# Attention rows kept in divided form, norm weight applied at the attention output, squares taken from PSUM, Newton steps on GpSimd

### What does this kernel compute?

```
x  = query_input                                     # (2, 4096, 2048) f32
n  = layernorm(x)                                    # (x - mean) / sqrt(var + 1e-5)
q  = (rms_norm(n, norm_query_w) @ W_in.T).reshape(B, S, 16, 128) @ W_q.T
k, v = patterns @ W_k.T, patterns @ W_v.T            # 16 heads, 1024 patterns, 128 wide
o  = softmax(sigmoid(beta) * q @ k.T) @ v            # per head
x  = x + rms_norm(o.flat, norm_retrieved_w) + n      # rms_norm over all 2048 columns
m  = layernorm(x)
x  = x + ((silu(m @ Wg * sg) * (m @ Wu * su)) @ Wd) * sd     # Wg, Wu, Wd int8, 8192 inner
```

### What does the change do?

- The second residual sum is kept divided by its scale c = 1 + r of the first layer norm: one VectorE pass over 1024 columns gives A x ratio + x, in place of two passes over 512 columns each. The scale c comes back in the down stage, by a ScalarE pass over each residual tile.
- The norm weight `wr` is multiplied in when the attention output leaves PSUM: two VectorE instructions of 128x128 in place of one of 128x256.
- The squares for the RMS norm are taken from that PSUM bank, one ScalarE instruction of 128x128 with a row sum per head and tile, four to a slot; they wait for the two VectorE instructions. The passes over 1024 columns of `A` go.
- The Newton steps for tiles 4 to 7 and for half 0's second norm, and the first norm's scaling of tiles 4 to 7, run on GpSimd.
- `rows_g` is placed by fixed steps. The load of `wr` is issued earlier; weights 2 and 3 are issued behind pattern 2, and the rows 4 to 7 wait for weight 2 or 3 in place of 1.

```diff
+        t_wr = s_wr.dma(sp, wr, wr_d)
         pool.wait(t_x[0])
         load_pat(0)
         load_w(0)
         pool.wait(t_x[3])
         load_pat(1)
         load_w(1)
-        load_w(2)
-        load_w(3)
...
+            ops = [op(lambda En: En.tensor_scalar(dst.bitcast(I32), src.bitcast(I32), -0.5, 1597463007.0,
+                                                  ALU.mult, ALU.add), dve)]
+            if eng is dve:
+                ya, yb = nwa[:, 0:n], nwb[:, 0:n]
+                for _ in range(3):
+                    ops += [op(lambda En: En.tensor_tensor(ya, dst, dst, ALU.mult)),
+                            op(lambda En: En.scalar_tensor_tensor(yb, ya, -0.5, src, ALU.mult, ALU.mult)),
+                            op(lambda En: En.scalar_tensor_tensor(dst, yb, 1.5, dst, ALU.add, ALU.mult))]
+            else:
+                ya, yb = npa[:, 0:n], npb[:, 0:n]
+                for _ in range(3):
+                    ops += [op(lambda En: En.tensor_tensor(ya, dst, dst, ALU.mult)),
+                            op(lambda En: En.tensor_tensor(yb, ya, src, ALU.mult)),
+                            op(lambda En: En.tensor_scalar(ya, yb, -0.5, 1.5, ALU.mult, ALU.add)),
+                            op(lambda En: En.tensor_tensor(dst, ya, dst, ALU.mult))]
...
+        def ln_more(j, n):
+            t = dve.tick(lambda En: En.reciprocal(ic2[:, j:j + n], c13[:, j:j + n, 2]), *t_c1[j:j + n])
+            t_ic2[j // 4] = dve.tick(lambda En: En.scalar_tensor_tensor(e2[:, j:j + n], ic2[:, j:j + n], EPS_LN,
+                                                                  ic2[:, j:j + n], ALU.mult, ALU.mult), t)
+
...
         def ln_apply(j, t_nb):
             r, c = r1[:, 2 * j:2 * j + 2], c1[:, 4 * j:4 * j + 4]
+            if j >= 4:
+                t_nqs[j] = pool.tick(lambda En: En.tensor_scalar(ns[j % 2], xb[j % 4], r[:, 1:2], c[:, 0:1],
+                                                                 ALU.mult, ALU.add), t_nb, t_x[j], nsfree[j % 2])
+                return
             t_nqs[j] = act.tick(lambda En: En.activation(ns[j % 2], xb[j % 4], AF.Identity, bias=c[:, 0:1],
                                                          scale=r[:, 1:2]), t_nb, t_x[j], nsfree[j % 2])
...
-            jobs = {}
+            jobs = {(1, 1): [lambda: ln_more(0, 4)]}
...
+                    run_all(newton(d, u, 4, tk[jj], pool))
                 else:
-                    run_all(tk["ops"][5:])
                     t = tk[jj][0]
                     for j in (jj, jj + 1):
                         tk[j] = ln_cols(j, t)
+                    if jj == 6:
+                        ln_more(4, 4)
             for jj, s in ((4, 3), (6, 6)):
                 at(s, 0, lambda jj=jj: nw(jj, 0))
-                at(s, 1, lambda jj=jj: nw(jj, 1))
+                at(s, 2, lambda jj=jj: nw(jj, 1))
             for j, s, p in ((4, 3, 2), (5, 3, 3), (6, 6, 3), (7, 7, 1)):
                 at(s, p, lambda j=j: ln_apply(j, tk[j]))
             for j, k0, s, p in ((4, 0, 4, 2), (4, 8, 4, 3), (5, 0, 5, 2), (5, 8, 6, 2),
...
             if c == 3:
                 pat_done[n] = t
                 load_pat(n + 2)
+                if n == 0:
+                    load_w(2)
+                    load_w(3)
             if eng is act:
...
                 i0 = 4 * (s % 4) + j - 1
                 r = rs[:, i0:i0 + 2]
                 t = dve.tick(lambda En: En.reciprocal(r, u3[:, :, 128]), t)
-                t = dve.tick(lambda En: En.tensor_tensor(A3[:, j0:j0 + 2, h * 128:(h + 1) * 128], u3[:, :, 0:128],
-                                                         r.unsqueeze(2).to_broadcast([128, 2, 128]), ALU.mult),
-                             t, *(t_nqs if hf else t_nqs[:4]))
+                hs = slice(h * 128, (h + 1) * 128)
+                dve.wait(t, t_wr, *(t_nqs if hf else t_nqs[:4]))
+                for i in range(2):
+                    ta = dve.tick(lambda En, i=i: En.scalar_tensor_tensor(
+                        A3[:, j0 + i, hs], u3[:, i, 0:128], r[:, i:i + 1], wr[:, hs], ALU.mult, ALU.mult))
+                t_A[hf] = ta
+                for i in range(2):
+                    t = act.tick(lambda En, i=i: En.activation(junk, u3[:, i, 0:128], AF.Square, scale=r[:, i:i + 1],
+                                                               accum_out=ssq3[:, j0 + i, h:h + 1]), ta, t_junk[0])
+                    t_junk[0] = t
                 bank_free[b] = [t]
-                t_A[hf] = t
+                t_sq[hf] = t
 
...
-        def squares(j, c, *toks):
-            n = 1024
-            t = act.tick(lambda En: En.activation(ns[j % 2][:, 0:n], A3[:, j, c * n:(c + 1) * n], AF.Square,
-                                                  accum_out=ssq[:, 2 * j + c:2 * j + c + 1]), nsfree[j % 2], *toks)
-            nsfree[j % 2] = t
-            t_ssq[(j, c)] = t
-
-        t_ssq = {}
 
...
-        def rows_g(hf, banks):
+        def rows_g(hf, banks, eng):
 
             j0 = hf * 4
...
 
             def mean():
-                t_rq[0] = dve.tick(lambda En: En.tensor_tensor(m, s2[:, :, 0], s2[:, :, 1], ALU.add),
-                                   *[t_ssq[(j, c)] for j in js for c in (0, 1)])
-                t_rq[0] = dve.tick(lambda En: En.tensor_scalar(m, m, 1.0 / E, EPS_RMS, ALU.mult, ALU.add), t_rq[0])
-
-            nw = newton(q, m, 4, t_rq)
-            steps += [[mean] + nw[:5], nw[5:]]
-
-            def scaled(j, hh):
-                cs = slice(hh * 512, (hh + 1) * 512)
-                tok["t3"] = dve.tick(lambda En: En.scalar_tensor_tensor(
-                    t3, A3[:, j, cs], rq[:, j:j + 1], wr[:, cs], ALU.mult, ALU.mult),
-                    t_rq[0], t_wr, tok.get("t3"))
+                t = t_sq[hf]
+                for n in (8, 4, 2):
+                    t = dve.tick(lambda En, n=n: En.tensor_tensor(s3[:, :, 0:n], s3[:, :, 0:n], s3[:, :, n:2 * n],
+                                                                  ALU.add), t)
+                t = dve.tick(lambda En: En.tensor_tensor(m, s3[:, :, 0], s3[:, :, 1], ALU.add), t)
+                t_rq[0] = dve.tick(lambda En: En.tensor_scalar(m, m, 1.0 / E, EPS_RMS, ALU.mult, ALU.add), t)
+
+            def ratio():
+                t_rq[0] = dve.tick(lambda En: En.tensor_tensor(q, q, ic2[:, j0:j0 + 4], ALU.mult), t_rq[0], t_ic2[hf])
+
+            at(0, mean, *newton(q, m, 4, t_rq, eng))
+            at(3, ratio)
 
             def summed(j, hh):
-                x, c = xg[j % 3], c1[:, 4 * j:4 * j + 4]
-                cs = slice(hh * 512, (hh + 1) * 512)
-                tok["t3"] = dve.tick(lambda En: En.scalar_tensor_tensor(
-                    x[:, cs], x[:, cs], c[:, 2:3], t3, ALU.mult, ALU.add), t_x[j], t_c1[j], tok["t3"])
-                tok[(j, hh)] = tok["t3"]
-                if hh == 3:
-                    t_spill[j] = s_spill[j].dma(sp, x1sp_d[j], x, tok["t3"])
-
...
+                dve.wait(tok[(j, hh)])
+                for i in (2 * hh, 2 * hh + 1):
+                    t = dve.tick(lambda En, i=i: En.bn_stats(st[:, i * 6:(i + 1) * 6], x[:, i * 512:(i + 1) * 512]))
+                if hh == 1:
+                    t = dve.tick(lambda En: En.bn_aggr(mv, st), t)
+                    tok[j] = [dve.tick(lambda En: En.tensor_scalar(u, mv[:, 1:2], e2[:, j:j + 1], None, ALU.add), t)]
+
+            def root(j):
+                run_all(newton(r2[:, j:j + 1], u1[:, 2 * j:2 * j + 1], 1, tok[j], eng))
+
+            def shift(j):
+                mv = mv2[:, 2 * j:2 * j + 2]
+                tok[j][0] = dve.tick(lambda En: En.scalar_tensor_tensor(
+                    n2[:, j:j + 1], mv[:, 0:1], -1.0, r2[:, j:j + 1], ALU.mult, ALU.mult), tok[j][0])
...
             for i, j in enumerate(js):
-                at = base + 4 * (i + 2) + 1 if i < 3 else len(steps) + 1
-                while len(steps) < at + 5:
-                    steps.append([])
-                if hf == 0:
-                    steps[at].append(lambda j=j: squares(j + 4, 1, t_A[1]))
-                steps[at].append(lambda j=j: x1n(j))
-                for k, k0 in ((3, 0), (4, 8)):
-                    steps[at + k].append(lambda j=j, k0=k0: x1T_part(hf, j, k0, banks[(k0 // 8) % len(banks)]))
-            while not steps[-1]:
-                steps.pop()
-            return steps
+                p0 = 4 + 6 * i
+                for k, f in enumerate((summed, summed, stats, stats)):
+                    at(p0 + (0, 2, 3, 5)[k], lambda f=f, j=j, k=k: f(j, k % 2))
+                at(p0 + 5, lambda j=j: root(j))
+                at(p0 + 8, lambda j=j: shift(j))
+                at(p0 + 9, lambda j=j: x1n(j))
+                for k, k0 in ((11, 0), (13, 8)):
+                    at(p0 + k, lambda j=j, k0=k0: x1T_part(hf, j, k0, banks[(k0 // 8) % len(banks)]))
+            return sorted(plan, key=lambda e: e[0])
...
         first_rows()
         for j in range(4, NT):
-            t_x[j] = s_x[j % 4].dma(sp, xb[j % 4], x_d[j], t_nqs[j - 4], t_w[1])
-        t_wr = s_wr.dma(sp, wr, wr_d)
```

(131 more changed lines are left out.)

### What did one profiled run look like?

One profiled execution on the slowest core, in us unless ns is written; L12 is line 12 of the kernel. 1 busy time (PEld: TensorE's weight loads), 2 busy tenths in 40 slices (PEclk: granted clock), 3 DMA queues, 4 the chain that ended last, 5 costly groups with the idle time before them and its releaser, 6 DMA issues.

```text
span 1679.8 us, 20054 instructions; the slowest of 8 cores (1672.8 to 1679.8 us)
## 1 busy us (share of the span) xinstructions
PE 1595.2 (95%) x8190; PEld 765.9 (46%) x8353; DVE 347.1 (21%) x704; ACT 282.5 (17%) x327; POOL 139.1 (8%) x267
## 2 busy tenths in 40 slices
PE   3789997899999999999999999999999999999998
PEld 2445554444444444444444444444444444444443
DVE  4464338448111000000000000000000200200202
ACT  5466664522100000000000000000000000000000
POOL 1110000011111000000000000000110000000000
PEclk9999998999999999999999999999999999999999
DMA  8743355346444222222222222222332432622512
GB/s 190 180 75 63 51 126 155 142 149 232 171 154 151 76 75 76 76 76 75 76 75 76 76 75 76 75 76 76 113 126 75 130 125 82 177 76 78 173 51 76
DMA packets 51067, 178.74 MB, mean 106 GB/s; under 512 B 5664, under 2 KB 5920, under 8 KB 47648
## 3 DMA queue, kind: packets, MB, share of 16 engines
q0 software_dynamic: 37872, 133.32, 26.5%
q1 hardware_dynamic: 8352, 35.66, 6.0%
q10 hardware_dynamic: 4752, 8.46, 2.1%
HBM read 120.92 MB, written 16.78 MB: 82 GB/s over the span
## 4 chain that ended last, share of the span: by engine, by line
PE 88%; DVE 5%; issue 3%; DMA 2%; ACT 1%; DVEq 0%; another core or an unknown queue 0%; ACTq 0%; SPq 0%
PE PS L716 51%; PE PS L814 25%; PE PS L451 6%; PE PS L494 2%; PE PS L472 2%; DMA arena<-patT 1%; DVE arena L563 1%; DVE bns_s L278 1%; PE PS L316 1%; DVE arena L570 1%; DMA arena<-x 0%; PE PS L422 0%; DMA out<-arena 0%; ACT arena L336 0%; DVE arena L331 0%
## 5 line engine op out<-in xcount | busy, mean ns | idle before, releaser
L716 PE MATMUL PS<-arena 128*128 128x512 bf16 x4013 | 881.7, 379 | 4.7 <-issue 0.2
L716 PEld LDWEIGHTS PS<-arena 128*128 128x128 bf16 x4096 | 400.9, 98 | 483.4 <-issue 2.5
L814 PE MATMUL PS<-arena 128*128 128x512 bf16 x2007 | 440.0, 379 | 2.2
L814 PEld LDWEIGHTS PS<-arena 128*128 128x128 bf16 x2048 | 200.4, 98 | 241.6
L736 DVE SCALAR_TENSOR_TENSOR arena<-PS,cols_s,arena 128x1024 bf16<-128x1024 f32 (+1 forms) x78 | 85.2, 1092 | 749.8 <-PE PS L716 749.7
L733 ACT ACTIVATE arena<-PS,cols_s 128x1024 bf16<-128x1024 f32 (+1 forms) x78 | 74.8, 959 | 769.1 <-PE PS L716 767.0
L478 ACT ACTIVATE arena<-PS 128x1024 bf16<-128x1024 f32 x128 | 128.4, 1022 | 85.0 <-PE PS L472 84.6
L451 PE MATMUL PS<-arena 128*128 128x512 bf16 x502 | 128.1, 398 | 4.6 <-DVE arena L331 2.1
L95 POOL DMA_DIRECT2D arena<-wg x78 | 41.2, 528 | 841.7 <-PE PS L716 752.6
L803 DVE TENSOR_TENSOR arena<-PS,arena 128x512 f32<-128x512 f32 x32 | 22.1, 691 | 392.1 <-PE PS L814 382.2
L494 PE MATMUL PS<-arena 128*128 128x129 bf16 x1024 | 81.1, 222 | 3.3 <-ACT arena L478 3.3
(11 more groups left out here) (57 smaller groups left out, 339.4 us busy)
## 6 DMA issues: line engine op xcount, KB each, us to landing
arena<-wg POOLq DMA_DIRECT2D x78, 512.0 KB, 3.5
arena<-wu POOLq DMA_DIRECT2D x78, 512.0 KB, 4.2
arena<-wd POOLq DMA_DIRECT2D x64, 512.0 KB, 3.5
arena<-x SPq DMA_DIRECT2D x16, 1024.0 KB, 10.2
arena<-winT POOLq DMA_DIRECT2D x26, 512.0 KB, 5.6
x1sp<-arena SPq DMA_DIRECT2D x8, 1024.0 KB, 4.3
arena<-x1sp ACTq DMA_DIRECT2D x32, 256.0 KB, 6.1
out<-arena SPq DMA_DIRECT2D x32, 256.0 KB, 5.8
```

Of the source, the lines that this page charges most:

```text
L716: f = lambda En, n=n, hf=hf, hc=hc, b0=b0, w=w: En.matmul(bank(b0 + n), w[:, hc * 128:(hc + 1) * 128], x1T[hf][:, hc, :], start=(hc == 0), ...
L814: return lambda En: En.matmul(bank(j), fuse[:, ic, j * 128:(j + 1) * 128], wdb[(q * 16 + g) % 8][:, c * 512:(c + 1) * 512], start=(ic == 0 ...
```

### How fast was the old version?

| | |
|---|---|
| time, median of 3 (lowest to highest) | 1679.87 us (1678.56 to 1680.08) |
| the profiled execution's own time | 1681.31 us |
| its span, slowest core | 1679.8 us (cores 1672.8 to 1679.8) |
| TensorE matmul busy | 1595.2 us, 95% |
| VectorE / ScalarE / GpSimd busy | 347.1 / 282.5 / 139.1 us |
| gate and up matmuls, line 716 | 881.7 us busy, idle before them 4.7 us |
| down matmuls, line 814 | 440.0 us busy, idle before them 2.2 us |
| chain that ended last | PE 88%, DVE 5%, issue 3%, DMA 2%, ACT 1% |

### What happened to the run time?

The kernel now needs 0.58% more time.

The changed kernel takes 1689.62 us (median of 4, 1688.97 to 1690.4); the kernel before, run beside it, 1679.97 us. The ratio is 1.0058, 95% interval 1.004 to 1.0075: slower by about 9.7 us, where about 6 us faster was forecast. The profiled spans are 1687.4 and 1679.8 us, 7.6 us apart.

What follows compares the result with a forecast made beforehand. TensorE sets the end, and only the 337 us of attention can give or take time. Minus 12.5, plus 14, minus 6, minus 1 make about minus 6, so 1674 us, range 1658 to 1693.

Steps and rivals of the forecast that it cites:

- The squares' stall: Slots 10 to 21: squares ahead of the next exponential stall TensorE 1.5 or about 0.8 us a slot, plus 14 us.
- The pattern term: Third head's patterns, queued behind weights 2 and 3: issuing them ahead ends a 14.08 us TensorE wait, minus 12.5 us.
- the half clock of the forecast: Half projection after the pattern wait: said to run at half clock, 3.43 instead of 1.73 us.
- the forecast's other terms: Squares in slots 10 to 21 plus 14, slots 22 to 31 minus 6, slots 1 to 9 zero, feed-forward hand-over minus 1.
- Slots 22 to 31: Last ten attention slots: VectorE's passes roughly halve, the squares' stalls come on top, minus 6 us net.
- The forecast's slower case: Attention: stalls stay in full, GpSimd's chain holds up VectorE, time near 1690 us; chance of slower 0.33.
- slots 1 to 9: Early attention slots: departing Newton steps and scalings about pay for the squares, zero; in the slower case 7 to 10 us lost.
- The feed-forward: Hand-over from attention to half 1's feed-forward: minus 1 us; the feed-forward stages themselves were said to run without gaps.

### Why the forecast failed

**The main cause.** The forecast was about 6 us less; the kernel took 9.7 us more. It is slower because it takes the squares from PSUM in 128 small ScalarE instructions that stand in front of the exponentials in ScalarE's order and wait for VectorE. With the squares alone put back to passes over SBUF, and all else of the change kept, the kernel took 1668.4 us, some 11 us less than before the change (1680) and 21 us less than the full change (1689.6); slots 11 to 21, which the change had taken from 83.8 to 98.1 us, took 84.0. Without any squares it took 1657.1.

**The squares' stall: right.** The forecast said that each pair of squares would hold up the next exponential, and TensorE through the score banks, by 1.5 us in slots without a new head and 0.8 in the others, 14 us for twelve slots. A slot's timeline showed 1.53 and the next 0.62 us, and eleven of those slots grew by 14.3 us. Its parts were less exact than their sum: a pair took 0.91 us where 1.15 was forecast, and began 1.27 us behind the value matmuls where about 1 was. Moved behind other exponentials, the same squares cost 12.8 us less, so it is the order, not only ScalarE's work; most of the rest came back as value matmuls waiting for the bank that the squares read, 16.5 us.

**The pattern term: the step that failed.** The forecast said that TensorE waits 14.08 us for the third head's patterns, behind weights 2 and 3, and runs the next half projection at half clock, and took back 12.5 us for issuing them first (its terms as listed, 14.08 plus 1.70 less 3, give 12.8). The slots 2 to 10, which hold this wait, took 96.39 us before and 96.76 after. Three things were wrong in the term. First, the 14.08 us of the chain of waits are the load's whole way from issue to landing, not a wait: TensorE ran matmuls for most of it, as the timeline of the slowest core before shows, and stood still for 4.48 us.

```profile
53.76 1.89 PE L451 MATMUL PS<-arena 128*128 128x512 bf16 x8
...
59.15 1.89 PE L451 MATMUL PS<-arena 128*128 128x512 bf16 x8
65.52 0.58 PE L415 MATMUL PS<-arena,gm_s 128*128 128x512 bf16 x1 [4.48 <-DMA arena<-patT]
...
67.61 3.62 PE L451 MATMUL PS<-arena 128*128 128x512 bf16 x8
```

Second, the load that is issued at 51.19 us, behind the second head's last use of the buffer, is the fourth head's pattern, which is not issued any earlier by the new order of weights 2 and 3; the changed kernel waits 4.7 us for it. With the new order of loads alone, the kernel before still waited 4.1 and 5.5 us for it on two cores, and the mean of its core spans was 1677.1 us against 1675.2.

Third, a pattern in time is worth about half of the term. Core 2 of the same execution of the kernel before had to wait only 0.66 us:

```profile
60.61 0.38 PE L415 MATMUL PS<-arena,gm_s 128*128 128x512 bf16 x1 [0.66 <-DMA arena<-patT]
...
61.73 1.89 PE L451 MATMUL PS<-arena 128*128 128x512 bf16 x8
```

Its half projection took 1.89 us, where that of the slowest core took 3.62 behind the long wait, at a granted clock of 0.51 from 65.5 to 71.3 us; so the half clock of the forecast was there. For slots 2 to 10 core 2 took 89.8 us and the slowest core 96.4: 6.6 us, not 12.5. Nor is that gain had by helping one load. With rows 6 and 7 held back so that the fourth head's pattern came in time, four of the eight cores waited for no pattern any more and the mean core took 3.9 us less, but on the slowest core the next pattern was 4.6 us late, and the kernel took 1679.0 us, ratio 0.9994 (0.9983 to 1.0005). Between 44 and 70 us the DMA engines of the slowest core before are busy 0.94 of the time at 238 GB/s, with rows, weights and patterns together. That this traffic as a whole makes the load long is argued, not shown: a kernel with less of it was not tried.

With this term at zero, the forecast's other terms sum to plus 7 us; the spans differ by 7.6 and the times by 9.7. That it comes so near is in part luck: slots 22 to 31 gave 3.3 us less than forecast, and the start and the feed-forward together 3.3 us more.

**Slots 22 to 31: right in direction, too large.** Forecast 6 us less, measured 2.7. VectorE's work did fall, by 29% in 60 us of it (46.94 to 33.16 us). With the squares put back to passes over SBUF the stretch took 92.2 us in place of 101.4, 9.2 us less; the small squares took 6.5 of that.

**The forecast's slower case was met in its number, about 1690 us, and not in its reason.** It had slots 22 to 31 save nothing, held up by GpSimd's chain of Newton steps, and slots 1 to 9 lose 7 to 10 us. Slots 22 to 31 saved 2.7 us; with these Newton steps back on VectorE the kernel took 1690.6 us, no less; and slots 2 to 10 lost 0.4 us on the slowest core, 1.8 on the mean one.

**The feed-forward** gained 3.2 us where 1 was forecast. In its first 103 us TensorE (first columns: matmuls, then weight loads, with their number in brackets) got through 547 weight loads in place of 530, at a granted clock of 1.00 in place of 0.98, here before and after:

```profile
337.40:440.40 103.00, 99.95 (x519) 48.23 (x530) 57.70 (x144) 23.10 (x27) 13.75 (x26) 0.98 0.50 182
348.20:451.20 103.00, 102.55 (x546) 49.42 (x547) 46.16 (x119) 22.09 (x32) 13.76 (x26) 1.00 0.52 185
```

The new ScalarE pass in the down stage, 26 us in all, did not hold up TensorE there; its idle time before the down matmuls is 0.0 us.

### What carries over to other kernels?

In a chain of waits, the length of a DMA piece runs from the issue of the load. What it can give back is the idle time of the engine that waited for it and what that idle time costs behind it: 4.48 us of 14.08 here, and 6.6 us with the low clock that followed. Look at every core: the wait was 0.7 us on one and 5.8 on another, and a cure that reaches most cores does not move a time that the slowest sets. Before moving work onto an engine with free time, look at what stands behind it in that engine's order: 0.9 us of squares that wait for another engine cost TensorE 1.5 us in a slot, on a ScalarE that was busy 67% of slots 11 to 21. A change of many parts is best split early: eleven microseconds of gain were hidden under 21 of loss.

### What was not expected of the hardware?

GpSimd's small product takes 0.19 us, but 1.14 us when VectorE has just begun a pass with two operands in SBUF; it ends when that pass ends (280.70 and 280.64 us). In the changed kernel (timeline, VectorE and then GpSimd):

```profile
279.36 1.28 DVE L596 SCALAR_TENSOR_TENSOR arena<-arena,rq_s 128x1024 f32<-128x1024 bf16 x1
```

```profile
279.56 1.14 POOL L275 TENSOR_TENSOR npa_s<-r_s 128x1 f32<-128x1 f32 x1 [2.81 <-DVE r_s L264]
280.84 0.19 POOL L276 TENSOR_TENSOR npb_s<-npa_s,u_s 128x1 f32<-128x1 f32 x1
```

The same shows at 294.97 and 311.77 us. The Trainium skill, "SBUF — State Buffer", section "Who interferes with whom", says that a VectorE instruction with two SBUF inputs contends with a GpSimd instruction that reads SBUF; the trace agrees, with 1.14 against 0.19 us.
